# Two biases of a feed-forward block as rows of its matrix products, and a new share of its work between ACT and DVE

**Profiler page.** How to read it: one execution, slowest core, us unless ns; L and a number is a source line. 1 busy time by engine, 2 the same in 40 slices (tenths; PEclk the granted TensorE clock), 3 DMA queues, 4 the chain that set the end, 5 groups by cost and what they waited for, 6 DMA issues and landing times. The chain is left out here.

```text
span 1428.7 us, 34424 instructions
## 1 busy us (share of the span) xinstructions
PE 1225.1 (86%) x12080; PEld 911.1 (64%) x12081; DVE 976.0 (68%) x2192; ACT 782.2 (55%) x1988; POOL 264.7 (19%) x265
## 2 busy tenths in 40 slices
PE   2979688946698999994799999999999999976785
PEld 1746455625577888883467777777777777763565
DVE  5744374457886656664677777777777777847998
ACT  2466336644585445452355555555555555646885
POOL 0235214440550222222100000000000000000123
PEclk9989988976999999997799999999999999997897
DMA  7411211120688768785300000000000000000000
GB/s 218 134 30 46 68 47 41 46 64 23 205 239 292 238 219 258 245 259 121 109 2 12 12 13 11 11 11 11 11 11 11 11 11 0 2 1 1 14 14 26
DMA packets 56924, 110.56 MB, mean 77 GB/s; under 512 B 6074, under 2 KB 32836, under 8 KB 56468
## 3 DMA queue, kind: packets, MB, share of 16 engines
q1 hardware_dynamic: 50244, 100.88, 21.4%
q0 software_dynamic: 6576, 8.29, 3.5%
HBM read 48.96 MB, written 16.58 MB: 46 GB/s over the span
## 5 line engine op out<-in xcount | busy, mean ns | idle before, releaser
L2105 ACT ACTIVATE m_xn<-psum 125x336 f32<-125x336 f32 x256 | 116.2, 454 | 112.2 <-PE psum L2021 112.2
L2097 ACT ACTIVATE m_w_lo<-psum,a_max 112x375 f32<-112x375 f32 x256 | 148.5, 580 | 6.9 <-DVE a_max L2160 6.9
L2021 PEld LDWEIGHTS psum<-ident,m_w_lo 112*125 112x125 f32 x768 | 114.2, 188 | 39.2 <-DVE m_w_lo L2170 13.8
L2021 PE MATMUL psum<-ident,m_w_lo 112*125 112x112 f32 x768 | 130.9, 279 | 7.6 <-DVE m_w_lo L2170 5.6
L1637 ACT ACTIVATE m_xn<-psum,m_b 128x128 f32<-128x128 f32 x280 | 79.8, 369 | 93.1 <-PE psum L1566 90.2
L2160 DVE TENSOR_REDUCE a_max<-psum 112x2 f32<-112x750 f32 x128 | 118.9, 929 | 9.9 <-PE psum L2010 9.7
L2090 ACT ACTIVATE m_w_hi<-psum 128x375 f16<-128x375 f32 x128 | 62.7, 490 | 110.7 <-PE psum L1993 110.7
L2170 DVE TENSOR_SCALAR m_w_lo<-m_w_lo,a_recips 112x375 f32<-112x375 f32 x256 | 112.7, 442 | 5.0
L1936 POOL TENSOR_TENSOR a_base<-xs,a_bo 112x256 f32<-112x256 f32 x16 | 12.1, 759 | 527.8 <-DVE xs L2192 527.8
L2035 PE MATMUL psum<-m_xn,m_w_lo 125*64 125x112 f32 x1536 | 102.8, 269 | 6.4 <-DVE a_oT_lo L2180 4.6
L2035 PEld LDWEIGHTS psum<-m_xn,m_w_lo 125*64 125x64 f32 x1536 | 75.8, 138 | 43.2 <-issue 18.1
(11 more groups left out here) (295 smaller groups left out, 3271.9 us busy)
## 6 DMA issues: line engine op xcount, KB each, us to landing
m_raw<-m_w_hi SPq DMA_DIRECT2D x18, 512.0 KB
m_raw<-m_w_lo SPq DMA_DIRECT2D x18, 512.0 KB
xT_hi<-m_w_hi SPq DMA_DIRECT2D x17, 512.0 KB
xT_lo<-m_w_lo SPq DMA_DIRECT2D x17, 512.0 KB
a0h_vb<-a_v SPq DMA_DIRECT2D x16, 421.9 KB
m_w_hi<-m_w_in SPq DMA_DIRECT2D x26, 256.0 KB, 3.8
m_w_lo<-m_w_in SPq DMA_DIRECT2D x26, 256.0 KB, 3.5
a0kv_ctx<-ctx_in SPq DMA_DIRECT2D x16, 375.0 KB, 7.1
```

The costliest lines, as they stand in the source:

```text
L2021: last = nc.tensor.transpose(ps_pt[:, t * NQ:(t + 1) * NQ], p[:, t * KW:(t + 1) * KW], g.ident[0:NQ, 0:NQ])
L2097: nc.scalar.activation(pf[h % P_BUFS][:, :], psum[0:NQ, h % 4, 0:NK], ACT.Exp, bias=neg_max[h // 2 % 4][:, h % 2:h % 2 + 1], accum_out=sum ...
L2105: nc.scalar.activation(pT[h % T_BUFS][:, :], ps_pt, ACT.Copy).then_inc(s["p_out"], 1)
```

**Starting point.**

- median of 3 runs: 1433.26 us (1428.08 to 1434.88)
- profiled execution: 1430.45 us
- its span in the profile: 1428.7 us
- granted TensorE clock, mean: 0.936
- PE busy: 1225.1 us (86%)
- DVE busy: 976.0 us (68%)
- ACT busy: 782.2 us (55%)
- GpSimd (POOL) busy: 264.7 us (19%)

**Task.**

```python
# x: (16, 112, 256); w1: (256, 1024); w2: (1024, 256)
x = x + ffn(layernorm(x), w1, b1, w2, b2)

def float2fix(x, bits):            # to multiples of 2**-bits
    return round(x * 2**bits) / 2**bits

def ffn(x, w1, b1, w2, b2):
    h = float2fix(x @ w1 + b1, 8)
    y = interp(h, X, Y)            # exact GELU at 33 points of [-4, 4], linear between
    y = where(h > 4, h, where(h < -4, 0, y))
    h = float2fix(y, 8)
    return float2fix(h @ w2 + b2, 8)
```

**Modification.** Both biases are loaded onto three partitions and cut there into three float16 terms, on DVE in the last batch of the attention before. A row product with ones adds them in PSUM: one more product of 448 columns per tile in `up`, and one of 256 columns per output in `down`. ACT then rounds a tile straight from PSUM, with half a segment added in the same constant, and takes the segment from DVE. DVE finds the distance one step later than before, and the half segment is subtracted in `part`. Outputs are read and rounded on ACT into four buffers, and DVE subtracts the rounding constant and adds the residual in one operation; nothing is left on GpSimd.

```diff
+ROUND_UP = ROUND + HALF_SEG
+SEG_STEP = SEG_ROUND - ROUND_UP - HALF_SEG
+TERMS = 3
 def ffn1_buffers(g, where):
-    f.b1, f.b2 = sbuf(g, where, "f_b1", [P, FT]), sbuf(g, where, "f_b2", [NQ, D])
+    f.rows = sbuf(g, where, "f_rows", [TERMS, FF + D], F16)
+    f.b1, f.b2, f.ones = f.rows[:, 0:FF], f.rows[:, FF:], g.zeros[0:TERMS, 0:CW // 2].bitcast(F16)
 def ffn1_homes(g, f, m, a1):
+    f.biases = a1.room[3][0:TERMS, 4 * HPAIRS * NQ + 2 * 8 * NK:].bitcast(F32)[:, 0:FF + D]
-    loads = [(f.b1[:, :], w["L1_ffn_b1"]), (f.b2[:, :], w["L1_ffn_b2"].partition_broadcast(NQ))]
+    loads = [(f.biases[:, 0:FF], w["L1_ffn_b1"].rearrange("p f -> (p f)").partition_broadcast(TERMS)),
+             (f.biases[:, FF:], w["L1_ffn_b2"].partition_broadcast(TERMS))]
 # attention1, DVE
+                def bias_rows(step):
+                    raw, both = f.biases, f.rows[:, :]
+                    if step == 0:
+                        v.tensor_scalar(below[:, :], g.ident[0:TERMS, 0:1], -W_SCALE, W_SCALE, ALU.mult,
+                                        ALU.add).then_inc(f.s_rows, 1)
+                        v.memset(f.ones, 1.0).then_inc(f.s_rows, 1)
+                        dve.wait_ge(f.s_w.sem, f.s_w.total)
+                        dve.wait_ge(f.s_rows, 1)
+                        v.tensor_scalar(both, raw, below[:, :], None, ALU.mult).then_inc(f.s_rows, 1)
+                    if step == 1:
+                        dve.wait_ge(f.s_rows, 3)
+                        v.scalar_tensor_tensor(raw, raw, W_SCALE, both, ALU.mult, ALU.subtract).then_inc(f.s_rows, 1)
+                    if step == 2:
+                        dve.wait_ge(f.s_rows, 4)
+                        v.tensor_scalar(both, raw, g.ident[0:TERMS, 2:3], None, ALU.mult).then_inc(f.s_rows, 1)
+                    if step == 3:
+                        dve.wait_ge(f.s_rows, 5)
+                        v.tensor_tensor(raw, raw, both, ALU.subtract).then_inc(f.s_rows, 1)
+                    if step == 4:
+                        dve.wait_ge(f.s_rows, 6)
+                        v.tensor_copy(f.b1.rearrange("r (f p) -> r f p", p=P),
+                                      raw[:, 0:FF].rearrange("r (p f) -> r f p", f=FT)).then_inc(f.s_rows, 1)
+                        v.tensor_copy(f.b2, raw[:, FF:]).then_inc(f.s_rows, 1)
...
+                        if not more and h % 2 == 1:
+                            bias_rows(h // 2)
 # ffn1, PE
-                    wait(pe, s["hidden"], n - UP_BANKS + 1)
+                    wait(pe, s["rounded"], n - UP_BANKS + 1)
+                    nc.tensor.matmul(ps, b1[:, f * P:(f + 1) * P], f_ones[:, 0:CW], start=True, stop=False)
...
                         if f == 0:
                             wait(pe, s["out"], (c - 1) * CB + j + 1)
+                            nc.tensor.matmul(psum[0:NQ, UP_BANKS + j, 0:D], f_ones[:, 0:NQ], b2, start=True, stop=False)
...
+                pe.wait_ge(f.s_rows, 8)
 # ffn1, ACT
-                def hidden(n):
-                    c, f = tiles[n]
-                    act.wait_ge(s["up"], n + 1)
-                    nc.scalar.activation(t_in[n % BUFS][:, :], psum[:, f % UP_BANKS, 0:CW], ACT.Identity,
-                                         bias=b1[:, f:f + 1], scale=UNSCALE).then_inc(s["hidden"], 1)
                 def rounded(n):
-                    i = n % BUFS
-                    act.wait_ge(s["hidden"], n + 1)
+                    c, f = tiles[n]
+                    act.wait_ge(s["up"], n + 1)
                     wait(act, s["frac"], n - BUFS + 1)
-                    nc.scalar.activation(t_round[i][:, :], t_in[i][:, :], ACT.Identity,
-                                         bias=ROUND).then_inc(s["rounded"], 1)
+                    nc.scalar.activation(t_round[n % BUFS][:, :], psum[:, f % UP_BANKS, 0:CW], ACT.Identity,
+                                         bias=ROUND_UP, scale=UNSCALE).then_inc(s["rounded"], 1)
+                def segment(n):
+                    i = n % BUFS
+                    act.wait_ge(s["rounded"], n + 1)
+                    nc.scalar.activation(t_seg[i][:, :], t_round[i][:, :], ACT.Identity,
+                                         bias=SEG_STEP).then_inc(s["seg"], 1)
...
+                def output(b):
+                    act.wait_ge(s["down"], b + 1)
+                    wait(act, s["added"], b - 3)
+                    nc.scalar.activation(out_n[b % 4][:, :], psum[0:NQ, UP_BANKS + b % CB, 0:D], ACT.Identity,
+                                         bias=ROUND, scale=UNSCALE).then_inc(s["out"], 1)
                 for n in steps:
                     if in_work(n):
-                        hidden(n)
+                        rounded(n)
                     if in_work(n - 3):
                         total(n - 3)
                     if in_work(n):
-                        rounded(n)
+                        segment(n)
                     if in_work(n - 3):
                         hi(n - 3)
                     if in_work(n - 1):
                         ends(n - 1)
+                    if n >= OUT_AT and (n - OUT_AT) % FT < CB // 2:
+                        for _ in range(2):
+                            output(outputs)
+                            outputs += 1
 # ffn1, GpSimd
-                def output(b):
-                    pool.wait_ge(s["out_r"], b + 1)
-                    nc.gpsimd.tensor_tensor(xs[:, b, :], out_n[b % 2][:, :], xs[:, b, :], ALU.add).then_inc(s["added"], 1)
 # ffn1, DVE
-                def segment(n):
-                    i = n % BUFS
-                    dve.wait_ge(s["rounded"], n + 1)
-                    wait(dve, s["right"], n - BUFS + 1)
-                    v.tensor_scalar(t_seg[i][:, :], t_round[i][:, :], ROUND + HALF_SEG, SEG_ROUND, ALU.subtract,
-                                    ALU.add).then_inc(s["seg"], 1)
                 def distance(n):
...
-                    v.scalar_tensor_tensor(t_frac[i][:, :], t_seg[i][:, :], SEG_ROUND - ROUND, t_round[i][:, :],
+                    v.scalar_tensor_tensor(t_frac[i][:, :], t_seg[i][:, :], SEG_STEP, t_round[i][:, :],
                                            ALU.subtract, ALU.subtract).then_inc(s["frac"], 1)
 # part
-                    v.scalar_tensor_tensor(t_frac[i][:, :], t_frac[i][:, :], -1.0 / SEG, t_right[i][:, :], ALU.mult,
+                    v.scalar_tensor_tensor(t_frac[i][:, :], t_frac[i][:, :], HALF_SEG, t_right[i][:, :], ALU.subtract,
                                            ALU.mult).then_inc(s["part"], 1)
 # line
-                    v.tensor_tensor(t_frac[i][:, :], t_frac[i][:, :], t_left[i][:, :], ALU.add).then_inc(s["y"], 1)
+                    v.scalar_tensor_tensor(t_frac[i][:, :], t_frac[i][:, :], -1.0 / SEG, t_left[i][:, :], ALU.mult,
+                                           ALU.add).then_inc(s["y"], 1)
                 def output(b):
-                    t = out_n[b % 2][:, :]
-                    dve.wait_ge(s["down"], b + 1)
-                    wait(dve, s["added"], b - 1)
-                    v.scalar_tensor_tensor(t, psum[0:NQ, UP_BANKS + b % CB, 0:D], UNSCALE, b2[:, :],
-                                           ALU.mult, ALU.add).then_inc(s["out"], 1)
                     dve.wait_ge(s["out"], b + 1)
-                    v.tensor_scalar(t, t, ROUND, ROUND, ALU.add, ALU.subtract).then_inc(s["out_r"], 1)
+                    v.scalar_tensor_tensor(xs[:, b, :], out_n[b % 4][:, :], ROUND, xs[:, b, :], ALU.subtract,
+                                           ALU.add).then_inc(s["added"], 1)
                 for n in steps:
                     if in_work(n - 2):
                         rise(n - 2)
-                    if in_work(n):
-                        segment(n)
+                    if in_work(n - 1):
+                        distance(n - 1)
                     if in_work(n - 2):
                         part(n - 2)
-                    if in_work(n):
-                        distance(n)
+                    if in_work(n - 4):
+                        lo(n - 4)
                     if in_work(n - 2):
                         line(n - 2)
-                    if in_work(n - 4):
-                        lo(n - 4)
-                    if n >= OUT_AT and (n - OUT_AT) % FT < CB // 2:
+                    if n > OUT_AT and (n - OUT_AT - 1) % FT < CB // 2:
```

More of the change, by code:

```diff
@@ L142, in build @@
             renew_semaphores(g)
-            ffn1_homes(g, f, m)
+            ffn1_homes(g, f, m, a1)
             attention1(g, "ln2", m, a1, f)
@@ L1799, in ffn1_buffers, with ffn1_homes @@
     f = Named()
-    f.b1, f.b2 = sbuf(g, where, "f_b1", [P, FT]), sbuf(g, where, "f_b2", [NQ, D])
+    f.rows = sbuf(g, where, "f_rows", [TERMS, FF + D], F16)
+    f.b1, f.b2, f.ones = f.rows[:, 0:FF], f.rows[:, FF:], g.zeros[0:TERMS, 0:CW // 2].bitcast(F16)
     return f
-def ffn1_homes(g, f, m):
+def ffn1_homes(g, f, m, a1):
     w = g.w
+    f.biases = a1.room[3][0:TERMS, 4 * HPAIRS * NQ + 2 * 8 * NK:].bitcast(F32)[:, 0:FF + D]
```

(60 more changed lines are left out.)

**Effect.** Faster: a run takes 0.93% less time than it did.

| | before | after |
|---|---|---|
| median | 1431.79 us (1428.08 to 1434.88, 4 runs) | 1417.61 us (1417.06 to 1420.62, 4 runs) |
| span of the profiled execution | 1428.7 us | 1415.3 us |
| PE / DVE / ACT / GpSimd busy, us | 1225.1 / 976.0 / 782.2 / 264.7 | 1237.3 / 962.4 / 781.6 / 237.7 |

The ratio is 0.9907 with a 95% interval of 0.9885 to 0.9929: the changed kernel is 14 us faster.

What follows compares the result with a forecast made beforehand. The prediction took DVE to bound the feed-forward at 3.11 us a tile, then ACT and PE together near 2.9. Gains of 6.7, 5.5 and 1 us, together 13, less charges of 2.5 and 1.5: 1433.3 - 13 + 4 = 1424 us, range 1415 to 1432.

Steps and rivals of the forecast that it cites:

- the outputs 5.5 us inside the tiles and 1 us at the end: Feed-forward outputs: one ACT and one DVE pass side by side, 0.84 us a step instead of 1.76; 5.5 us less, end 1 us.
- the term: Kernel end: one DVE pass and the GpSimd addition before the last store shrink to one pass, 1 us less.
- DVE sets the pace at 3.11 us: Feed-forward: DVE, busy 19.77 of 20 us, sets the 3.11 us step that handles one 128x448 tile.
- the forecast's first term: Feed-forward tiles: taking the 404 ns segment from DVE cuts 3.11 us to near 2.9; 32 tiles give back 6.7 us.
- ACT and PE near 2.9 us: Feed-forward after the change: ACT with six operations and PE with one more product bind together near 2.9 us a tile.
- my 0.2 us: Feed-forward: PE's added 448-column product per tile costs about 0.2 us, estimated from 18.16 us for some eighteen products a tile.
- PE has little slack: 1.5 us: Chunk change: PE has little slack left where its clock was 0.74 after waits; 1.5 us charged against the gain.
- The feared case: After a chunk change PE stays at 1.2 GHz for eight more tiles, each 2.8 us longer: 22 us back, 1446 us.
- 2.5 us for the preparation of the bias rows: Last attention batch: eight DVE operations, some 7 us of DVE work in a chain of short waits, charged at 2.5 us.

Runs made afterwards that it cites:

- the changed kernel's second trace: The changed kernel measured again with no edit: 1420.0 us median beside 1434.29 us for the kernel before, ratio 0.9887.

**Why the prediction came out as it did.**

The forecast was 1424 us between 1415 and 1432, faster by over 0.5% with a chance of 0.6. The time was 1417.6 us. Direction and range held; the gain was 14 us where 9 were forecast, and several steps behind the 9 were off, partly in opposite directions. That the time fell inside the range is therefore luck in part. Below, "tiles" is the stretch from the first to the last of the 32 `f_right` of the feed-forward, "end" what follows it, and "attention" what lies between the residual of batch 13 and the last `xT_lo` before the feed-forward.

**The main cause is the share of the outputs.** The kernel before read each output from PSUM on DVE, rounded it in a second DVE pass and added it to the residual on GpSimd. With only this put back into the changed kernel, the time went from 1420.0 to 1426.3 us. That is 6.3 of the 14.3 us between the kernels in that set of runs (1434.3 to 1420.0). In the traces it is 5.1 to 5.3 us in the tiles and 1.4 to 2.9 us at the end, by which trace of the changed kernel is taken. The forecast gave the outputs 5.5 us inside the tiles and 1 us at the end. Inside, two outputs lengthened each of six steps by 1.6 us and now lengthen it by 0.6 to 0.7 us where PE isn't late. Part of the 1.6 us was GpSimd's doing: DVE's second pass of an output took 0.29 us while GpSimd was idle and 0.54 to 0.60 us where it ran beside a short GpSimd addition. At the end the term was mis-sized: I counted one output's passes, but four outputs follow each other there. Before, this took 4.4 us from the first output pass to the store (starts, from the timeline of the kernel before):

```profile
1420.71 0.42 DVE L2413 SCALAR_TENSOR_TENSOR f_out<-psum,f_b 112x256 f32<-112x256 f32 x1 [1.91 <-PE psum L2287]
...
1425.14 0.32 SPq L2263 DMA_DIRECT2D out<-xs  x1
```

The changed kernel took 1.9 us:

```profile
1409.89 1.37 ACT L2382 ACTIVATE f_out<-psum 112x256 f32<-112x256 f32 x4 [1.92 <-PE psum L2322]
...
1411.77 0.32 SPq L2296 DMA_DIRECT2D out<-xs  x1
```

**"DVE sets the pace at 3.11 us" failed; an opened ring of waits is the second cause.** I read this from a DVE that was busy 19.77 of 20 us. The step was a ring of waits: DVE's last operation of an old tile, ACT's sum of it, ACT's rounding of the new tile behind that sum, DVE's segment behind the rounding. DVE alone needs 2.98 us. With nothing changed in the kernel before but ACT's order, rounding first, the steps went from 3.11 to 2.98 us, the tiles from 106.6 to 101.9 us and the time from 1433.9 to 1427.4 us. Of that, 4.7 us lie in the tiles, where the edit acts; the rest isn't shown to be its effect. The change opens the ring because the bias pass is gone and the rounding reads PSUM at the head of ACT's step: with the segment back on DVE but the rounding there, DVE had no such wait, and the step was 2.98 us as well. The chain of waits of the kernel before had it in plain sight (start us, us): the rounding on ACT and the operations on DVE behind it, again after 3.1 us.

```profile
1327.51 0.57 ACT f_round L2317
1328.41 0.62 DVE f_frac L2395
1329.57 0.55 DVE f_frac L2401
1330.62 0.57 ACT f_round L2317
```

**The segment's move from DVE to ACT, the centre of the forecast's first term, brought next to nothing.** With it alone put back the kernel took 1420.5 us beside 1420.0, and the tiles 94.8 us beside 93.6. It lowers the plain step from 2.98 to 2.76 us, but PE, at 2.84 us a tile, could not follow, and two output steps grew from 3.65 us to 6.6 and 4.4 us. The forecast put 6.7 us for 32 tiles on this move alone; measured were 1.2 us for it and 4.7 us for the ring.

**"ACT and PE near 2.9 us": near for both, but PE by two errors that nearly cancel.** ACT's six passes take 2.76 us. The timeline of the changed kernel shows 0.42 us from the start of the pass that reads PSUM to the next, and 0.47 us for those that read SBUF:

```profile
1379.97 0.56 ACT L2347 ACTIVATE f_round<-psum 128x448 f32<-128x448 f32 x1
1380.39 0.60 ACT L2368 ACTIVATE f_sum<-f_frac 128x448 f32<-128x448 f32 x1
1380.86 0.60 ACT L2353 ACTIVATE f_seg<-f_round 128x448 f32<-128x448 f32 x1
...
1382.72 0.56 ACT L2347 ACTIVATE f_round<-psum 128x448 f32<-128x448 f32 x1
```

The old bias pass took 0.52 us from its start to the next (1330.08 to 1330.60 us with the rounding first), 0.10 us more, though it read the same PSUM tile. Its bias was a column of SBUF, one value per partition, and now it is a constant. The Trainium skill, page "ScalarE: Activation LUTs", section "What ACT_TABLE_LOAD costs", says that each per-partition pointer operand adds about 93 ns. The trace agrees, with 0.10 us.

PE was read as needing 2.8 us a tile before the change, from a busy share of 18.16 of 20 us; with 0.2 us more that would have been 3.0 us, not 2.9. It needed 2.45 us, and its new product cost twice my 0.2 us, which together makes 2.84 us. In the changed kernel its pieces start as follows, at full clock: the last product of `down`, the row product, and the next `up`.

```profile
1329.24 0.27 PE L2322 MATMUL psum<-m_w_hi,f_h_lo 128*112 128x256 f16 x1
1329.45 0.36 PE L2305 MATMUL psum<-zeros,f_rows 3*128 3x448 f16 x1
1329.74 0.93 PE L2309 MATMUL psum<-xT_hi,m_w_hi 128*128 128x448 f16 x4
```

That is 0.50 us from the first to the third. In the kernel before it was 0.11 us, and one tile took 2.45 us where PE waited for nothing:

```profile
1361.51 0.27 PE L2287 MATMUL psum<-m_w_hi,f_h_lo 128*112 128x256 f16 x1
1361.62 0.92 PE L2275 MATMUL psum<-xT_hi,m_w_hi 128*128 128x448 f16 x4
...
1364.07 0.92 PE L2275 MATMUL psum<-xT_hi,m_w_hi 128*128 128x448 f16 x4
```

So a product over three rows costs 0.39 us a tile, while an ordinary one of 448 columns takes 0.19 us (1361.62 to 1362.38 us for four). With the row products left out of the changed kernel, PE's tile took 2.44 to 2.45 us again. The Trainium skill, page "TensorE: Matmul & The Clock Gate", section "Back-to-back issue gap", has N / 2.4 + 2.5 ns for an isolated product of N columns at full clock, from which I estimate 189 ns for 448. The ordinary products agree with 0.19 us; the row product is a term of its own that no run here split further.

**"PE has little slack: 1.5 us" was the right worry at under a third of its price.** PE needed 2.84 us a tile at full clock, by the chain of the changed kernel:

```profile
1357.59 1.24 PE psum L2309 x6
1358.83 1.31 PE psum L2322 x12
1360.43 1.24 PE psum L2309 x6
```

It waited for the outputs at the change of chunks (1.38 and 1.75 us), its granted clock fell there to a mean of 0.77 and then 0.55 in 5 us stretches, so to 1.2 GHz for part of the time, and from then on, at 2.84 us a tile against ACT's 2.76, it was the slowest engine up to the next outputs. Those had to wait for it:

```profile
1370.56 0.71 ACT L2382 ACTIVATE f_out<-psum 112x256 f32<-112x256 f32 x2 [3.14 <-PE psum L2322]
```

One step took 6.6 us for this and one 4.4 us. Without the row products all output steps were 3.35 us and the tiles 5.5 us shorter. The feared case, eight more tiles at 1.2 GHz, didn't come: from 1355 to 1380 us the granted clock was 1.00 again.

**"2.5 us for the preparation of the bias rows": 1.1 us.** Moved into DVE's wait at the end of the batch, the preparation gave exactly this back between the residuals of batch 13 and 14, 34.16 to 33.07 us, with 33.08 us before. But the attention stage was 4 us longer in the changed kernel, 70.4 us against 66.2. It was as long in a kernel without bias rows, the kernel before with ACT's rounding first (70.3 us), and only 67.4 us in the changed kernel without its row products. The remainder goes with the granted clock in the last projection, between the residuals of batch 14 and 15. That took 20.0 us before, 22.7 us changed, 23.7 us in the kernel before with the rounding first and 20.1 us without the row products, where the clock from 1280 to 1285 us was 0.91, 0.50, 0.50 and 0.93. These are the busy times of that stretch in the kernel before, in the changed kernel, and in the kernel before with ACT's order changed:

```profile
1280.00:1285.00 5.00, 3.69 (x43) 3.48 (x42) 0.62 (x1) 0.86 (x2) 0.00 (x0) 0.91 0.00 0
```

```profile
1280.00:1285.00 5.00, 3.70 (x28) 3.35 (x25) 0.62 (x1) 0.54 (x1) 0.00 (x0) 0.50 0.00 0
```

```profile
1280.00:1285.00 5.00, 3.70 (x22) 3.35 (x19) 0.62 (x1) 0.54 (x1) 0.00 (x0) 0.50 0.00 0
```

At 0.50 the same PE time did 28 and 22 products, at 0.91 it did 43. In all three PE was busy only 3 to 4 of each 5 us from 1265 to 1275 us. What decides when the level changes stays open, and each kernel but the changed one has only one trace here.

In sum, the tiles and the end gave 16.0 us. The outputs, the opened ring and the segment made this, and the row products held 5.5 us of it back; the parts aren't independent and don't add exactly. Attention and fill took 4.8 us, of which 1.1 is shown to be the change's. The 2.2 us by which the changed trace was ahead at the residual of batch 13 were scatter: the changed kernel's second trace had 0.01 us.

**What to carry to other kernels.**

An engine that shows as full can still stand in a ring of waits with another: take the starts of one operation a step apart, add up what the engine alone needs from a stretch without waits, and follow the chain. A busy share can overstate that need: PE showed 18.16 of 20 us at a step of 3.11 us and needed 2.45 us. Here the order of two ACT passes was worth 4.7 us with no work moved. When three engines lie within 10% of each other, as PE, ACT and DVE do after the change (2.84, 2.76 and 2.67 us a tile), taking work from one is worth only the way to the next, and a small product on the third can take it back. At the end of a kernel, count every output that still has to pass, not one.

**What the runs showed of the hardware.**

A product over three rows and 448 columns cost PE 0.39 us in this stream, twice the 0.19 us of one over 128 rows. The Trainium skill, page "TensorE: Matmul & The Clock Gate", section "Why this matters for your kernels", says that a product over 32 rows takes as long as one over 128; few rows saved nothing here either, and cost more.

The addition on GpSimd took 0.73 us beside the short DVE passes of an output. Beside a run of DVE's passes with two SBUF operands, which stayed at 0.61 us, it took 3.49 or 4.02 us, and in two traces of other variants 8.54 and 21.36 us (spans on GpSimd are rough). The other way round, DVE's rounding pass of 112x256, with one SBUF operand, took 0.29 us with GpSimd idle, 0.36 to 0.37 us at the tail of a long addition and 0.54 to 0.60 us beside a short one. This is the GpSimd timeline of the kernel before:

```profile
1380.03 0.73 POOL L2359 TENSOR_TENSOR xs<-f_out,xs 112x256 f32<-112x256 f32 x1 [0.23 <-DVE f_out L2416]
1380.99 4.02 POOL L2359 TENSOR_TENSOR xs<-f_out,xs 112x256 f32<-112x256 f32 x1 [0.23 <-DVE f_out L2416]
```

The Trainium skill, page "SBUF — State Buffer", section "Who interferes with whom", says that a DVE instruction with two SBUF inputs contends with a GpSimd instruction that reads SBUF, and that issue order decides who blocks. The 3.49 and 4.02 us fit the first; no run here tested either by itself.
